# Issuing the per-expert weight prefetch from SyncE, in mid expert, instead of from ScalarE after the expert's first tile

### Which function is being tuned?

```python
B, S = 2, 2048           # 4096 tokens of 512 elements; E = 32 experts, K = 8, F = 192
x = x + layernorm(linear_attention(layernorm(x)))      # 16 heads of 128
# mixture of experts on h = layernorm(x)
weights, idx = top_k(softmax(h @ wg.T), 8); weights /= weights.sum(-1)
order = argsort(idx.reshape(-1))                       # 32768 rows, sorted by expert
xs = h[token_of(order)]
g = ragged_dot(xs, w1, group_sizes)                    # 512 -> 192, weights of the row's expert
u = ragged_dot(xs, v1, group_sizes)
ys = ragged_dot(silu(g) * u, w2, group_sizes)          # 192 -> 512
out = x + layernorm(zeros.at[token].add(ys * weight))
```

### What was edited?

The four weight DMAs of expert e+3 leave ScalarE's program. SyncE issues them, from its own queue, between the row loads of the expert's first batch (`n[0]` tiles) and those of its second (`n[1]` tiles). The buffers, the sizes and the condition waited for (`s_elo >= e + 2`) stay the same; the first three experts' weights were SyncE's before as well.

```diff
-        def load_weights(eng, e, i):
-            to = raws[i]
-            eng.dma_start(to[:, 0:W13], w13_in[bass.ds(e, 1), :, :].rearrange("a p n -> p (a n)")).then_inc(s_ewr[i], 16)
-            eng.dma_start(to[:, W13:W13 + HID], w2_in[bass.ds(e, 1), 0:P, :].rearrange("a p n -> p (a n)")).then_inc(s_ewr[i], 16)
-            for h in range(2):
-                eng.dma_start(to[h * 64:(h + 1) * 64, W13 + HID:RAW_N],
-                              w2_in[bass.ds(e, 1), P:FFN, :].rearrange("a p n -> p (a n)")).then_inc(s_ewr[i], 16)
-
         def moe_sp(sp):
+            def load_weights(e, i):
+                to = raws[i]
+                sp.dma_start(to[:, 0:W13], w13_in[bass.ds(e, 1), :, :].rearrange("a p n -> p (a n)")).then_inc(s_ewr[i], 16)
+                sp.dma_start(to[:, W13:W13 + HID], w2_in[bass.ds(e, 1), 0:P, :].rearrange("a p n -> p (a n)")).then_inc(s_ewr[i], 16)
+                for h in range(2):
+                    sp.dma_start(to[h * 64:(h + 1) * 64, W13 + HID:RAW_N],
+                                 w2_in[bass.ds(e, 1), P:FFN, :].rearrange("a p n -> p (a n)")).then_inc(s_ewr[i], 16)
+
...
                 with sp.Fori(0, n[0]) as t:
                     load_rows(first + t, sorted_dram[0][bass.ds(e * CAP + t * P, P), :])
+                if left > 3:
+                    sp.wait_ge(s_elo, e + 2)
+                    stand(sp)
+                    load_weights(e + 3, 1 - i)
                 with sp.Fori(0, n[1]) as t:
                     load_rows(first + n[0] + t, sorted_dram[1][bass.ds(e * CAP + t * P, P), :])
                 if left > 2:
...
                 tile(first, more)
-                if not (isinstance(e, int) and e + 3 >= EXPERTS):
-                    act.wait_ge(s_elo, e + 2)
-                    stand(act)
-                    load_weights(act, e + 3, (q + 1) % 2)
                 with act.Fori(1, n) as i:
                     tile(first + i, False)
```

More of the change, by code:

```diff
@@ L323, in moe_sp @@
             sp.wait_ge(s_m, BATCH * HEADS)
-            load_weights(sp, 0, 0)
+            load_weights(0, 0)
             for i in range(2):
@@ L329, in moe_sp @@
             sp.wait_ge(s_rec, 4 * TILES)
-            load_weights(sp, 1, 1)
+            load_weights(1, 1)
             sp.wait_ge(s_elo, 1)
-            load_weights(sp, 2, 0)
+            load_weights(2, 0)
             sp.wait_ge(s_tabd, 1)
```

### Where does the old version spend its time?

The page is one execution under the profiler, slowest core; times in us unless marked ns, Lnnn a source line. Parts: engine busy times, 40 slices in busy tenths (PEclk is TensorE's granted clock), DMA queues, the critical chain, the costliest instruction groups (busy, mean ns, idle before and its releaser), DMA issues.

```text
span 2656.1 us, 64284 instructions
## 1 busy us (share of the span) xinstructions
PE 2338.4 (88%) x12196; PEld 1999.1 (75%) x12197; DVE 1463.1 (55%) x4712; ACT 1255.2 (47%) x2706; POOL 943.2 (36%) x1015
## 2 busy tenths in 40 slices
PE   7999899999899999928988888788988889988990
PEld 6887588888688888827887777677887778877880
DVE  4455567777677777744444445454445444454446
ACT  3343466666556666524444343443444444444443
POOL 1211025454344545462333333233333333333332
PEclk9999999999999999959999999899999999999995
DMA  3233113332433333266777777777778777777767
GB/s 120 92 118 91 64 54 117 112 128 107 144 112 122 108 121 117 104 232 157 142 165 166 159 148 159 197 183 145 137 150 186 164 176 144 152 188 153 130 128 280
DMA packets 173371, 376.50 MB, mean 142 GB/s; under 512 B 21088, under 2 KB 21088, under 8 KB 173152
## 3 DMA queue, kind: packets, MB, share of 16 engines
q0 software_dynamic: 62816, 148.93, 28.8%
q1 hardware_dynamic: 97472, 188.63, 22.3%
q10 hardware_dynamic: 12992, 38.02, 4.3%
HBM read 182.68 MB, written 192.83 MB: 141 GB/s over the span
## 4 chain that ended last, share of the span: by engine, by line
DMA 26%; PE 11%; issue 8%; SPq 7%; DVEq 2%; DVE 2%; ACT 1%; POOL 1%; ACTq 0%; POOLq 0%
DMA BIG<-sorted_rows 24%; PE bank L413 2%; PE bank L415 2%; PE bank L414 2%; SPq L317 2%; PE bank L404 2%; SPq L342 1%; SPq L306 1%; DMA moe_sum<-X,aidx 1%; SPq L307 1%; ACT BIG L544 1%; DVE WB L632 1%; SPq L343 1%; DVEq L652 1%; POOL sorted_rows L1410 0%
## 5 line engine op out<-in xcount | busy, mean ns | idle before, releaser
L1367 POOL DMA_INDIRECT moe_sum<-X,aidx x292 | 460.3, 1576 | 950.1 <-issue 597.9
L868 PE MATMUL bank<-WB,XH 128*128 128x512 f32 x1536 | 478.3, 392 | 0.0
L413 PE MATMUL bank<-WB,XL 128*128 x1168 | 437.2, 374 | 25.1 <-DVE XL L644 24.3
L415 PE MATMUL bank<-WB,XH 128*128 x1168 | 410.5, 351 | 0.0
L414 PE MATMUL bank<-WB,XH 128*128 x1168 | 410.3, 351 | 0.0
L868 PEld LDWEIGHTS bank<-WB,XH 128*128 128x128 f32 x1536 | 290.6, 189 | 60.4 <-issue 0.5
L868 PE MATMUL bank<-WB,XL 128*128 128x512 f32 x768 | 316.6, 412 | 10.1 <-DVE XL L1172 10.1
L868 PE MATMUL bank<-WB,SH 128*128 128x512 f32 x1024 | 318.9, 393 | 0.0
L652 DVE SCALAR_TENSOR_TENSOR BIG<-BIG,bank x292 | 101.2, 347 | 386.0 <-ACT BIG L479 376.8
L404 PE MATMUL bank<-ident,BIG 128*128 128x128 f32 x1168 | 190.2, 287 | 131.6 <-DMA BIG<-sorted_rows 125.4
L404 PEld LDWEIGHTS bank<-ident,BIG 128*128 128x128 f32 x1168 | 135.4, 144 | 211.1 <-DMA BIG<-sorted_rows 188.0
(11 more groups left out here) (179 smaller groups left out, 4427.0 us busy)
## 6 DMA issues: line engine op xcount, KB each, us to landing
BIG<-sorted_rows SPq DMA_DIRECT2D x293, 274.0 KB
sorted_rows<-BIG SPq DMA_DIRECT2D x65, 274.0 KB
X<-x_in SPq DMA_DIRECT2D x64, 256.0 KB, 2.8
LATE<-w_in ACTq DMA_DIRECT2D x15, 768.0 KB
RAW<-w_in ACTq DMA_DIRECT2D x14, 768.0 KB
moe_sum<-LATE SPq DMA_DIRECT2D x34, 256.0 KB, 3.0
LATE<-x_in SPq DMA_DIRECT2D x32, 256.0 KB, 3.0
RAW<-wo_in SPq DMA_DIRECT2D x16, 512.0 KB, 3.5
```

The costliest lines, as they stand in the source:

```text
L413: nc.tensor.matmul(eu[s][:, 0:UP], XL[:, s, k, :], wh, start=k == 0, stop=False)
L415: last = nc.tensor.matmul(eu[s][:, 0:UP], XH[:, s, k, :], wl, start=False, stop=k == KC - 1)
L868: last = nc.tensor.matmul(ps, w, m, start=start and i == 0, stop=stop and i == len(terms) - 1)
L1367: nc.gpsimd.indirect_dma_start(acc_dram[:, :], bass.IndirectOffsetOnAxis(aidx[:, s:s + 1], 0), rows, None, compute_op=ALU.add).then_inc(s_ ...
```

### How long did it take before?

| what | value |
|---|---|
| kernel, median of three runs | 2657.79 us (2655.55 to 2663.71) |
| profiled execution, own time | 2657.79 us |
| its span | 2656.1 us |
| TensorE busy | 2338.4 us (88%) |
| VectorE, ScalarE, GpSimd busy | 1463.1, 1255.2, 943.2 us |
| mean granted TensorE clock | 0.947 of full speed |
| queue of SyncE (q1) | 188.63 MB, 22.3% of the 16 DMA engines |
| queue of ScalarE (q10) | 38.02 MB, 4.3% |
| queue of GpSimd (q0) | 148.93 MB, 28.8% |

### Faster or slower?

The kernel now needs 0.75% more time.

The changed kernel takes 2676.78 us (median of 20 runs, 2662.47 to 2692.46) against 2657.03 us before (median of 20, 2643.40 to 2670.68): ratio 1.0075, with a 95% interval of 1.0053 to 1.0096. It is slower by about 20 us.

A forecast was written before the change was run, and what follows sets the result against it. The prediction took TensorE to set the pace in the expert stage, with losses where experts meet. About -70 us at boundaries and +100 us in mid expert summed to +30 us: 2685 us, range 2610 to 2745 us.

The forecast's parts named there:

- The direction and the size: Whole kernel: slower, 2685 us, range 2610 to 2745 us; chances 0.60 slower, 0.12 within 0.3%, 0.28 faster.
- TensorE sets the pace inside an expert and the loss lies where experts meet: Expert stage: tiles follow every 3.90 us; at a boundary with weight loading two tiles took 11.38 us instead of 7.8.
- ScalarE's relief: Expert stage: the change removes four DMA issues from ScalarE; TensorE's waits for VectorE's split were 24.2 us before.
- What leaving the expert's start gives back: Expert boundaries: 2.5 us back at each, half of about 5 us of waits per load, about -70 us for 29.
- What the block costs in mid expert: Mid expert: TensorE stands 3 to 5 us once per expert, say 3.5 us, about +100 us for 29.
- The reason given for the stall: SyncE's queue: if it works in order, the row load behind the weights lands 5 to 8 us late, against 2 us slack.

The follow-up runs named there:

- behind all rows: The changed kernel with SyncE issuing the weights behind all row loads of the expert, just ahead of the padding writes: 2711.70 us, ratio 1.0205 to the kernel before.

### Why the change made the kernel slower, and where the prediction was right and wrong

**The main cause.** SyncE runs one program in order, and the change put a wait for VectorE in front of a row load that had no need of it. The wait (`s_elo`) is for the low weights of the next expert, whose making frees the raw buffer that the prefetch writes. Where the expert before has only two tiles and the first batch of this one has one or two, the low weights aren't done yet when SyncE arrives. Among experts 1 to 28 this is so in five, of two or four tiles, and in these five SyncE stood 31.1 us. They lost 60.6 us beyond 3.9 us for each tile, against 35.4 us before. That is 25.2 of the 30.7 us by which experts 1 to 28 became slower in the traces. With the weight transfers cut to a few bytes, ScalarE issuing them took 2616.44 us and SyncE 2630.25 us, so 13.8 of the 20 us are there without the bytes. Taking the need to wait away as well brought the five experts from 42.0 to 23.8 us, and the kernel from 0.9912 to 0.9869 of the time before. These two intervals overlap, and over all experts the traces differ by only 5.7 us. So it is shown in the five experts that the wait causes their loss; what it is worth in the kernel's time is read from them and not measured by itself. Moving the block one row load later also took the five down, to 31.8 us, while the kernel as a whole got slower (1.0179), because the block then met the padding writes.

**The direction and the size: right.** The prediction said slower, 2685 us within 2610 to 2745 us; measured were 2676.78 us. That the size came so near is partly luck: the forecast's +30 us were the difference of two large terms, -70 and +100 us, that it gave to all 29 weight loads, and most of the measured 20 us came from a wait that it had not in its sum.

**TensorE sets the pace inside an expert and the loss lies where experts meet: right.** Tiles still follow each other every 3.9 us where nothing disturbs them. ScalarE's relief gave nothing that shows: TensorE's wait for VectorE's split, behind ScalarE's part, is 23.1 us after 24.2.

**What leaving the expert's start gives back, taken as 2.5 us for each of 29 experts: right for large experts only.** In the ten experts of 11 tiles or more, the six tiles from the last one of the expert before on lost 66.9 us instead of 98.5, 3.2 us for each expert; counted from the expert's own first tile, six tiles lost 49.9 us instead of 67.1, 1.7 us for each. With ScalarE issuing, the first of these two stretches lost 75.9 us with the weights in mid expert and 92.5 us with them at the old place, which puts 1.7 us of it on the place; single executions don't tell more exactly. Over the kernel the term was too large. It took half of all of TensorE's waits, 5 us for each load, as the weights' share. But cutting the bytes altogether gave back 34 us and not 70, 1.2 us for each of 29 loads, and TensorE still waited 81.7 us for rows.

**What the block costs in mid expert, taken as 3.5 us for each of 29: right for large experts only.** In the same ten the three tiles around the block (the last two of the first batch and the first of the second) lost 34.4 us instead of 6.4, 2.8 us for each expert. The two terms cancel: the 14 large experts lost 154.3 us after and 152.6 us before. So the +30 us of the forecast did not come from where the forecast had them.

**The step that failed: all 29 loads were counted alike.** Half of the experts have four tiles or fewer, and "the start of an expert" and "mid expert" are there one or two tiles apart. The forecast looked at the queue and not at the wait that stands ahead of the block. In ScalarE's program that same wait cost nothing: before the change ScalarE issued each of the 29 loads at least 6.1 us after the low weights in question were done. SyncE, which runs ahead to fetch rows, came 3.7 to 8.1 us too early in five experts.

**The reason given for the stall, a row load behind the weights in one queue: true, but not what makes the difference.** The order can be seen. In expert 12, one of the five, the row load issued at 1724.09 us moved its first bytes at 1727.65 by the packet records, 3.6 us later, when the weights were nearly through, and TensorE, which waited for it, began 7.1 us after its issue. Before, with the weights on ScalarE's queue, the first bytes moved 2.0 us after the issue (1702.20 after 1700.15) with weight packets still running beside them, and TensorE began 6.2 us after it. The Trainium skill, page "DMA: Bandwidth & Descriptors", section "Queues, rings and completion order", says that a DMA engine takes the descriptors of one ring in order and goes round between rings a packet at a time. Both traces agree with it (3.6 and 2.0 us to the first bytes). But with the weights in mid expert on ScalarE's own queue the kernel took 2683.37 us (1.0107), no better than on SyncE's. So the bytes delay a row load from either queue. The Trainium skill, the same page, section "Issuing engines are not separate DMA queues", says that transfers started by different engines run on the same 16 DMA engines and interleave. The traces agree with it: the packets of the two queues run in the same microseconds from 1702.2 to 1706 us. The forecast had the row load 5 to 8 us late; in expert 12 it took 3.5 us longer than the 3.57 us of a load without weights beside it, and was issued 3.1 us later for the four issues ahead of it. That load of 3.57 us, which the forecast called alone, had packets of GpSimd's adds beside it.

**SyncE's four issues.** They take 3.1 us from the first to the row load behind them. With one transfer in their place the kernel came to 1.0053 instead of 1.0075, within each other's intervals, so they are worth about 6 us if anything, and not 26 or more.

**What stays open.** The times of two placements (one row later, behind all rows) were only explained afterwards, by the 8.9 us that SyncE needs from the weights to the next row load when the padding writes are between. How much of it is instructions and how much the row load's own conditions was not taken apart. Nor was a kernel run that keeps the weights' bytes and place and takes away the wait alone.

### What carries over to other kernels?

When transfers move to another engine's program, move the eye from the queue to the waits that go with them: a prefetch issue behind a wait, placed in the program that fetches the next tile's data, holds that data for as long as the wait lasts. Look for the smallest group of work (here experts of two tiles), as that is where an engine that runs ahead reaches the wait before its condition is met. And traffic spread away from a busy spot isn't free in the quiet one: here what the start of a large expert got back, its middle lost.

### What did the runs show of the hardware that was not expected?

- A row load of 0.28 MB took 3.57 us with no weights beside it (GpSimd's adds were). Beside the weights TensorE began on it 6.2 us after its issue when they were on another engine's queue (1700.15 to 1706.40) and 7.1 us when they were ahead in its own (1724.09 to 1731.23). Each is one load.
- Behind an idle time of TensorE its next matmuls can be slow, so a stall can cost more than its own length. Behind the wait of 10.66 us the four transposes of a row tile took 1.12 us, at a granted clock of 0.50 (1.2 GHz) over 1731.2 to 1732.4 us; the four at 1716.51 us took 0.60 us at a granted clock of 1.00 (2.4 GHz). In the expert stages before and after, all the groups behind the 14 longest waits for rows (4.2 to 10.7 us) took 1.11 to 1.12 us; behind shorter ones both were seen, 0.66 and 1.12 us.
- A compare and a branch in each of ScalarE's tiles cost nothing that can be measured (1.0015, 0.9982 to 1.0048).
